# A windowed-attention and feed-forward block: the softmax layout moved to the subtraction, whole bands for the last tokens, one value projection per 128 tokens, steps placed anew

**Profiler page.** How to read it: one execution, slowest core, us unless ns; L and a number is a source line. 1 busy time by engine, 2 the same in 40 slices (tenths; PEclk the granted TensorE clock), 3 DMA queues, 4 the chain that set the end, 5 groups by cost and what they waited for, 6 DMA issues and landing times.

```text
span 229.0 us, 3740 instructions; the slowest of 8 cores (222.8 to 229.0 us)
## 1 busy us (share of the span) xinstructions
PE 174.4 (76%) x1354; PEld 101.0 (44%) x1354; DVE 148.9 (65%) x222; ACT 153.6 (67%) x120; POOL 143.8 (63%) x103
## 2 busy tenths in 40 slices
PE   7638977775952998678598988696599768998692
PEld 6415334242510334213372531463236656794591
DVE  3389698899999699999369999573135601212202
ACT  2059999795979999699999999999700531010020
POOL 5659999899789999979959999993000000000000
PEclk9795599999995899999999999999679999555589
DMA  5999269037993500000144000032400046000000
GB/s 123 250 336 290 65 117 152 1 92 157 195 173 95 183 3 1 0 3 0 30 105 166 0 4 1 0 72 49 181 0 3 11 113 152 3 23 0 0 3 23
DMA packets 15251, 18.18 MB, mean 79 GB/s; under 512 B 1376, under 2 KB 13440, under 8 KB 15232
## 3 DMA queue, kind: packets, MB, share of 16 engines
q1 hardware_dynamic: 14400, 17.23, 30.6%
q10 hardware_dynamic: 832, 0.71, 1.2%
HBM read 12.42 MB, written 5.51 MB: 78 GB/s over the span
## 4 chain that ended last, share of the span: by engine, by line
PE 24%; DVE 23%; DMA 17%; issue 17%; ACT 10%; SPq 6%; POOL 1%; DVEq 1%; ACTq 1%; POOLq 0%
DVE ring L645 11%; PE lg_ps L917 8%; DMA band<-band_scratch 6%; ACT ring L429 5%; DMA band_scratch<-E_ 4%; DMA now<-features 3%; SPq L339 3%; PE lt_ps L964 3%; DMA group_w<-strain_pack 3%; PE turn_ps L939 3%; ACT E_ L456 3%; DVE lt_ps L637 2%; DVE now_ps L667 2%; ACT L456 2%; PE now_ps L950 1%
## 5 line engine op out<-in xcount | busy, mean ns | idle before, releaser
L577 POOL TENSOR_TENSOR ring<-past,now 128x896 f32<-128x896 f32 (+7 forms) x64 | 125.3, 2001 | 3.3 <-DVE now L624 2.6
L429 ACT ACTIVATE ring<-ring,posb 128x2048 f32<-128x2048 f32 (+7 forms) x64 | 117.1, 1894 | 1.9 <-POOL ring L577 1.9
L645 DVE TENSOR_TENSOR ring<-past,now_ps 128x1152 f32<-128x1152 f32 (+7 forms) x64 | 80.5, 1276 | 4.8 <-DMA now<-features 2.0
L917 PE MATMUL lg_ps<-ring,small 128*32 128x512 f32 (+14 forms) x512 | 67.1, 625 | 13.0 <-ACT ring L429 13.0
L592 POOL TENSOR_TENSOR rstd<-ve,minus_half 128x1 f32<-128x1 f32 x8 | 4.4, 555 | 71.6 <-DVE ve L752 71.6
L917 PEld LDWEIGHTS lg_ps<-ring,small 128*32 128x32 f32 x512 | 12.6, 115 | 38.2 <-ACT ring L429 18.8
L447 ACT ACTIVATE th<-lt_ps,half_bias 128x256 f32<-128x256 f32 x16 | 7.5, 467 | 17.7 <-DVE lt_ps L637 17.7
L939 PE MATMUL turn_ps<-ident,band 128*128 128x128 f32 x48 | 9.6, 328 | 6.5 <-DMA band<-band_scratch 6.0
L723 DVE COPY pt_sb<-turn_ps 128x512 f32<-128x512 f32 x12 | 8.2, 686 | 9.1 <-PE turn_ps L939 9.1
L1064 PE MATMUL sum_ps<-w,hT 128*128 128x256 f32 x48 | 12.6, 412 | 1.0 <-ACT hT L471 1.0
L939 PEld LDWEIGHTS turn_ps<-ident,band 128*128 128x128 f32 x48 | 7.0, 210 | 13.6 <-DMA band<-band_scratch 8.7
(11 more groups left out here) (144 smaller groups left out, 241.5 us busy)
## 6 DMA issues: line engine op xcount, KB each, us to landing
band<-band_scratch SPq DMA_DIRECT2D x6, 512.0 KB, 4.9
band_scratch<-E_ SPq DMA_DIRECT2D x4, 512.0 KB, 11.1
past<-features SPq DMA_DIRECT2D x4, 512.0 KB, 11.4
band_scratch<-E_ SPq DMA_DIRECT2D x28, 64.0 KB, 2.4
w<-w1T SPq DMA_DIRECT2D x1, 1024.0 KB, 10.4
w<-w2T SPq DMA_DIRECT2D x1, 1024.0 KB, 14.1
past<-features SPq DMA_DIRECT2D x4, 256.0 KB, 7.0
band<-band_scratch SPq DMA_DIRECT2D x4, 256.0 KB, 4.7
```

What stands on the lines that cost most here:

```text
L429: nc.scalar.activation(v, v, ACT.Gelu, bias=posb[:, u:u + 1]).then_inc(gelu_done, 1)
L577: nc.gpsimd.tensor_tensor(to, before, at, ALU.subtract).then_inc(diff_pool, 1)
L645: nc.vector.tensor_tensor(to, before, at, ALU.subtract).then_inc(diff_dve, 1)
L917: ins = nc.tensor.matmul(lg_ps[r % 2][32 * hg:32 * hg + 32, :].rearrange("p (h t) -> p h t", h=HPG)[:, :, lo:P], wlog[:, s, :], ring[:, g ...
```

**Starting point.**

- time, median of 2 runs: 233.31 us (233.0 to 233.62)
- the profiled execution's own time: 230.86 us
- its span, slowest core (core 1): 229.0 us (other cores 222.8 to 227.8)
- busy: PE / DVE / ACT / POOL: 174.4 / 148.9 / 153.6 / 143.8 us
- ScalarE busy in 80 to 160 us, by stretches of 20 us: 18.16, 19.48, 20.00, 19.89 us
- GpSimd busy in the same stretches: 19.01, 17.01, 20.00, 16.40 us
- granted clock of TensorE: 180 to 190, 190 to 200, 200 to 210, 210 to 220 us: 1.00, 0.79, 0.50, 0.52
- ScalarE table load ahead of the last exponentials: 1.28 us, from 179.28 us

**Computes.**

```python
# x (8, 512, 256); 16 heads of 16; a window of 64 positions for each token
disp = (x @ W_disp.T) by head;  val = (x @ W_val.T) by head
strain = disp_win - disp[:, :, :, None, :]              # (B, NH, T, 64, 16)
fused = strain @ strain_fused_w.T + strain_fused_b
bond_feats, damage_feats = fused[..., :BD], fused[..., BD:]
bond_logits = gelu(bond_feats + pos_feat) @ bond_out_w.T
damage = sigmoid(gelu(damage_feats) @ damage_out_w.T + damage_out_b)
weights = softmax(where(cmask, bond_logits - damage * 10.0, -inf))
out = einsum('bhtw,bhtwd->bhtd', weights, val_win)      # windowed values
x = layernorm(x + out @ c_proj_w.T)
h = gelu(x @ ternary(W1).T + b1)
x = layernorm(x + h @ ternary(W2).T + b2)
```

**Modification.**

- The subtraction of the maximum writes to `E_` in the permuted order, and the exponential is taken in place, over contiguous elements. For the last block VectorE subtracts one half of the tokens and GpSimd the other.
- The last block's band is skewed by eight DMAs of one queue, loaded whole, turned in four groups of 128 tokens and copied out to four places. Three groups of block 2's band are turned into the banks of `now_ps`.
- The values are projected once per 128 tokens, and DMAs from SBUF to SBUF fill the blocks that are shifted by 64 tokens.
- A one-element Exp is issued when the last gelu of the units is done, a one-element Gelu at step 78.
- At the start all rows of `group_w` and `small` go by one queue, and the small projection `posb` comes after that of the past features.
- Dummy matmuls stand at one place in place of two, and nearly all stages are issued at other steps.

```diff
 ALL = TB * UNITS
 
 TURN_AT = 2
-TANH_AT = (3, 9)
-COMBINE_AT = (4, 3)
-MASK_AT = (4, 15)
-
-EARLY_MAX_AT = 1
-MAX_AT = (5, 6, 6, 7)
-SUB_AT = (4, 7, 6)
-EXP_AT = (7, 9, 9, 10)
-BAND_AT = ((11, 11, 11), (12, 13, 13), (14, 14, 14), (15, 15, 15))
-COPY_AT = ((12, 13, 13), (13, 14, 14), (14, 15, 14), (15, 16, 16))
-WEIGH_AT = ((13, 14, 14), (15, 14, 15), (16, 15, 17), (16, 17, 17))
-LAST_BAND_AT = (10, 10, 10, 10, 16, 16, 21, 21)
-LAST_COPY_AT = (12, 12, 12, 12, 17, 17, 23, 25)
-LAST_WEIGH_AT = (11, 11, 12, 12, 21, 21, 22, 22)
-ATTN_AT = (16, 18, 19, 26)
-TURN_ATTN_AT = (17, 18, 19, 25)
-ATTN_OUT_AT = (18, 19, 19, 30)
-RESIDUAL_AT = (18, 19, 19, 7)
-PROJECT_AT = (19, 19, 22, 27)
-STATS_AT = (20, 20, 23, 30)
-NORM_AT = (21, 21, 25, 31)
-TOKENS_AT = (22, 21, 23, 30)
-TOKENS_OUT_AT = (22, 23, 26, 32)
-HIDDEN_BIAS_AT = ((22, 23, 24, 25), (25, 24, 24, 23))
-HIDDEN_AT = ((24, 23, 24, 31), (25, 24, 24, 32), (25, 24, 26, 32), (25, 25, 26, 35))
-GELU_AT = ((25, 25, 27, 27), (26, 26, 29, 29))
-FEED_BIAS_AT = (26, 25, 25, 29)
-FEED_AT = ((26, 25, 26, 36), (26, 26, 27, 37))
-FEED_STATS_AT = (27, 27, 29, 38)
-RESULT_AT = (28, 27, 32, 40)
+TANH_AT = (3, 6)
+COMBINE_AT = (4, 5)
+MASK_AT = (4, 6)
+
+EARLY_MAX_AT = 0
+MAX_AT = (5, 6, 6, 6)
+SUB_AT = (5, 6, 5, 7)
+EXP_AT = (7, 9, 8, 9)
+BAND_AT = ((11, 11, 11), (13, 13, 12), (14, 14, 13), (15, 15, 15))
+COPY_AT = ((13, 13, 11), (14, 14, 14), (15, 15, 14), (16, 16, 16))
+WEIGH_AT = ((14, 14, 14), (16, 15, 15), (17, 17, 16), (17, 17, 16))
+LAST_BAND_AT = (20, 21, 21, 21)
+LAST_COPY_AT = (17, 19, 21, 20)
+LAST_WEIGH_AT = (21, 21, 21, 22)
+ATTN_AT = (18, 18, 20, 28)
+TURN_ATTN_AT = (19, 18, 17, 25)
+ATTN_OUT_AT = (18, 19, 21, 28)
+RESIDUAL_AT = (19, 18, 17, 5)
+PROJECT_AT = (19, 19, 18, 28)
+STATS_AT = (21, 20, 26, 32)
+NORM_AT = (22, 21, 27, 34)
+TOKENS_AT = (24, 20, 23, 31)
+TOKENS_OUT_AT = (23, 22, 29, 37)
+HIDDEN_BIAS_AT = ((24, 23, 24, 24), (26, 23, 27, 24))
+HIDDEN_AT = ((25, 23, 28, 34), (26, 23, 28, 37), (26, 23, 28, 38), (26, 25, 30, 38))
+GELU_AT = ((26, 24, 25, 34), (27, 26, 26, 38))
+FEED_BIAS_AT = (26, 24, 30, 27)
+FEED_AT = ((26, 25, 34, 38), (26, 27, 35, 39))
+FEED_STATS_AT = (27, 27, 41, 39)
+RESULT_AT = (30, 29, 45, 40)
 LAST = 40
-FILL_AT = {2: 5, 6: 6}
-DISP_AT = {1: 1, 2: 7, 3: 10}
+GELU_SET_AT = 14
+FILL_AT = {28: 5}
+DISP_AT = {1: 1, 2: 6, 3: 10}
 FEAT_AT = {0: 2, 1: 2, 2: 10, 3: 13}
 FEAT_PARTS = ((1, 2), (2, 4))
-VALUES_AT = (15, 17, 19, 21)
-ABS_AT = (1, 2, 5, 6)
-TOTAL_AT = 6
-TERN_AT = (10, 15, 16, 17, 18, 23, 25, 28, 29, 32, 33, 39)
+VALUES_AT = (16, 17, 20, 23)
+ABS_AT = (0, 1, 3, 5)
+TOTAL_AT = 5
+TERN_AT = (10, 14, 15, 17, 20, 22, 26, 28, 30, 32, 33, 38)
 DVE_HEADS = 9
 POOL_HEADS = NH - DVE_HEADS
+HEADS = (9, 9, 9, 9)
 SPARE = (3 * HPG - DVE_HEADS) * P
 
...
@@ -246,6 +249,16 @@
 
             return (slice(0, 2), slice(2, 4)) if b == TB - 1 else (slice(0, QB),)
 
+        def weights(q):
+            return E_[:, q, :].rearrange("p q (w h) -> p q h w", h=HPG)
+
+        def weights_free(eng, b):
+
+            if b:
+                eng.wait_ge(skew_out[(b - 1) % 2], 32 * HG * ((b - 1) // 2 + 1))
+            else:
+                eng.wait_ge(scratch_zero, 64)
+
         def offsets(first, last):
+        def now_bank(n):
+            return now_ps[:, HPG * n:HPG * (n + 1), :].rearrange("p h t -> p (h t)")
+
         def band_bank(b, n):
 
             if b == TB - 1:
-                bank = lg_ps[0][:] if n == 3 else now_ps[:, HPG * n:HPG * (n + 1), :].rearrange("p h t -> p (h t)")
-                return bank
+                return lg_ps[0][:] if n == 3 else now_bank(n)
+            if b == TB - 2 and n < 3:
+                return now_bank(n)
             return turn_ps[:]
 
-        def last_part(j):
-
-            return band_bank(TB - 1, j % HG)[:, 2 * P * (j // HG):2 * P * (j // HG + 1)]
-
-        def last_turned(j):
-            return pt_sb[:].rearrange("p a h t -> p (a h t)")[:, 2 * P * (j % HG):2 * P * (j % HG + 1)]
+        def last_turned(n):
+
+            return pt_sb[:, n, :, :] if n < 2 else ring[:, (ALL - SLOTS + n - 2) % SLOTS, 0:HPG, :]
+
+        def last_turned_free(eng, n):
+
+            if n < 2:
+                eng.wait_ge(pv_done, HG * (TB - 1))
+            else:
+                eng.wait_ge(slot_used, ALL - SLOTS + n - 1)
 
...
 
         def features_ready(eng, b):
 
@@ -346,9 +367,9 @@
         def _(sp):
             tokens = xT.rearrange("(c p) t -> p c t", p=P)
             sp.dma_start(xp[:, :, W:W + P], tokens[:, :, 0:P]).then_inc(x_in, 16)
-            for hg in range(2):
+            for hg in range(HG):
                 group_rows(sp, hg)
-            sp.dma_start(biases[:], bias_rows).then_inc(rows_in, 16)
+            sp.dma_start(small[:], small_pack).then_inc(small_in, 16)
...
                                  E_[:].rearrange("p a n -> p (a n)")).then_inc(scratch_zero, 16)
 
 
-            def load_half(half):
-                sp.wait_ge(last_skew[half], 16 * HG)
-                sp.wait_ge(pt_full, HG * (TB - 1))
-                n = HG // PARTS
-                for part in range(PARTS):
-                    sp.dma_start(
-                        band[W * half:W * (half + 1), n * part:n * (part + 1), :, :].rearrange("p g s h -> p (g s h)"),
-                        scratch[1, W * half:W * (half + 1), part * ROW // PARTS:(part + 1) * ROW // PARTS]).then_inc(
-                        last_band[half], 16)
+            def shift_values(n):
+
+                sp.wait_ge(v_evac, n + 1)
+                sp.dma_start(V1[W:P, 2 * n, :, :], V1[0:W, 2 * n + 1, :, :]).then_inc(v_shift, 16)
+                if n < TB - 1:
+                    sp.dma_start(V1[0:W, 2 * n + 2, :, :], V1[W:P, 2 * n + 1, :, :]).then_inc(v_shift, 16)
 
             def load_bands(b):
-                sp.wait_ge(skew_out[b % 2], 32 * HG * (b // 2 + 1))
+                if b == TB - 1:
+                    sp.wait_ge(last_skew, 32 * HG)
+                else:
+                    sp.wait_ge(skew_out[b % 2], 32 * HG * (b // 2 + 1))
                 n = HG // PARTS
                 for part in range(PARTS):
 
@@ -399,19 +420,22 @@
                     sp.dma_start(now[f, :, (first - 1) * P:(last - 1) * P],
                                  feat[:, DVE_HEADS:NH, first * P:last * P]).then_inc(now_in[first], 16)
             sp.wait_ge(scratch_zero, 64)
+            for n in range(2):
+                shift_values(n)
             for b in range(TB):
                 if b >= 2:
 
                     for part in range(PARTS):
                         sp.wait_ge(band_in[part], 16 * (b - 1))
                 if b == TB - 1:
-                    skew(sp, b, 0, last_skew[0])
                     for half in range(2):
-                        load_half(half)
+                        skew(sp, b, half, last_skew)
                 else:
                     for half in range(2):
                         skew(sp, b, half, skew_out[b % 2])
-                    load_bands(b)
+                load_bands(b)
+                if b < 2:
+                    shift_values(b + 2)
                 if b >= 1:
                     store(b - 1)
             store(TB - 1)
...
             def exponentials(b):
-                if b:
-                    act.wait_ge(skew_out[(b - 1) % 2], 32 * HG * ((b - 1) // 2 + 1))
-                else:
-                    act.wait_ge(scratch_zero, 64)
                 for q in token_halves(b):
-                    act.wait_ge(sub_done, 2 * b + q.stop // 2)
-                    nc.scalar.activation(E_[:, q, :].rearrange("p q (w h) -> p q h w", h=HPG), logit[:, q, :, :],
-                                         ACT.Exp).then_inc(exp_done, (q.stop - q.start) // 2)
+                    if b == TB - 1 and q.start == 0:
+                        act.wait_ge(first_sub, 1)
+                    else:
+                        act.wait_ge(sub_done, b + 1)
+                    e = E_[:, q, :].rearrange("p q n -> p (q n)")
+                    nc.scalar.activation(e, e, ACT.Exp).then_inc(exp_done, (q.stop - q.start) // 2)
 
             def last_turned_act(j):
                 act.wait_ge(pt_full, HG * (TB - 1) + j + 1)
-                if j >= HG:
-                    act.wait_ge(pv_done, HG * (TB - 1) + j - HG + 1)
-                else:
-                    act.wait_ge(pv_done, HG * (TB - 1))
-                nc.scalar.copy(last_turned(j), last_part(j)).then_inc(pt_act, 1)
+                last_turned_free(act, j)
+                nc.scalar.copy(last_turned(j).rearrange("p h t -> p (h t)"), band_bank(TB - 1, j)).then_inc(pt_act, 1)
...
-
             act.dma_start(wd[:],
                           dispT.rearrange("(c p) n -> p c n", p=P)).then_inc(disp_in, 16)
-            act.dma_start(small[:], small_pack).then_inc(small_in, 16)
-            for hg in range(2, HG):
-                group_rows(act, hg)
+            act.dma_start(biases[:], bias_rows).then_inc(rows_in, 16)
             act.wait_ge(zeros_done, 1)
```

(169 more changed lines are left out.)

16 lines of the change are left out of this document (3 added, 13 removed).

**Outcome.** New time over old: 0.907, so faster.

The kernel after takes 211.84 us (median of 12 runs, 208.82 to 213.83), the kernel before 232.69 us (10 runs, 230.44 to 234.72). The ratio is 0.907, 95% interval 0.902 to 0.913: 9.3% faster, where 5% was forecast, and outside the range of 214 to 228 us.

The account below looks back on a forecast made before the run. ScalarE, with GpSimd close behind, was taken to set the pace until about 165 us, then one dependent chain of blocks 2 and 3. Gains 2 + 2 + 1 + 7 = 12 us gave 221 us from 233.3, 8 in 10 between 214 and 228.

Parts of the forecast that it names:

- the largest term: From the last block's first turned band to the reciprocal, 15.4 us: four turns and weighings need 8 us, 7 us gained.
- the stretch behind it: From the last reciprocal to the end: the 21.7 us stay, with 0 to 3 us to gain from the clock.
- The comparison of 3.60 with 1.11 us: Last block's weighings, each writing one half of the partitions, took 3.60 us; block 2's alternating halves 1.11 us.
- The first three terms: Ahead of the last block's turned band: 2 us from exponentials, 2 us from block 2, 1 us in the last block.
- 2 us for the exponentials: First part, in place and contiguous: ScalarE gains 1.1 us in each of three blocks; GpSimd nearly as full, so 2 us.
- 2 for block 2's earlier band and its banks: Block 2's exponentials issued one unit earlier, its band turned into banks awaiting no copy: last logits some 2 us sooner.
- 1 in the way to the last band: Last block: no 1.28 us table load, shorter exponentials, against eight skewing DMAs one after another; 1 us gained.
- The strongest way to the other side: GpSimd's subtraction lengthens as much as exponentials gain, block 2's feed-forward delays the last band: 234 us; no separate chance given.

**Why the prediction was too small.**

The forecast was a gain of 12 us in four terms, 221 us; the gain was 20.9 us. The direction and the places were right; the largest term was too small by 4 us, and the stretch behind it, for which the sum had nothing, gave 3.8 us.

**Main cause.** The last block of 128 tokens was handled in two halves and is now handled whole. That part alone, put into the kernel before, took it from 230.61 to 220.55 us (ratio 0.953), about half of the gain; with ten dummy matmuls behind the last projection as well (ten records in the trace, five instructions) it took 217.76 against 230.18 us (ratio 0.944; the whole change has 0.907). The stretch it acts on went from 15.4 to 4.2 us on the slowest core (12.7 to 4.1 in the median core). Here is that stretch in the chain of waits of a median core of the kernel before (core 0):

```profile
189.72 1.65 PE now_ps L950 x12
191.37 0.49 PE lg_ps L950 x4
...
192.15 0.61 ACT hT L471
192.81 1.99 PE sum_ps L1064 x8
194.80 1.97 PE lt_ps L964 x32
196.77 1.63 PE now_ps L950 x12
198.40 0.48 PE lg_ps L950 x4
198.88 3.54 PE lt_ps L964 x32
202.44 0.27 DVE rden L729
```

Three things went out of it. Block 2's feed-forward and the gelu that it waits for stood between the turns and the weighing, 2.9 us (191.86 to 194.80); now TensorE does it while the band is on its way. With the clock at 1.0 a half band costs as much to turn as a whole one (2.1 us for 16 transposes of 64 tokens by 128 offsets, 1.58 + 0.48 us for 16 of 128 by 128), so one of two rounds went. And the 64 weighing matmuls fell from 1.97 + 3.54 to 2.0 us.

**The step that failed: the low clock was taken as given, and priced too high.** The prediction counted 8 us for the four turns and four weighings "even at the low clock", and let the 21.7 us behind them stay. They took 4.2 and 17.9 us: 11.1 us gained where 7 were counted, and 3.8 where none was (0 to 3 were named beside the sum). The granted clock was 1.00 in both stretches. Before, it was 0.63 on average over the first of them on the slowest core (0.72 to 0.82 on the seven others), and 0.50 for the first 10 us of the second.

Of the 4 us missed in the first stretch, the clock is the larger part and the price at the low clock the smaller. In the kernel before with the whole band and the ten dummies, two cores had the clock at 0.50 from about 1 us into the turning on (mean of the stretch 0.56 and 0.59), and the stretch took 6.9 us there, 1.1 us less than the 8 counted. TensorE of one of them:

```profile
189.53 2.44 PE L936 MATMUL now_ps<-ident,band 128*128 128x128 f32 x12 [2.47 <-DMA band<-band_scratch]
191.76 1.06 PE L936 MATMUL lg_ps<-ident,band 128*128 128x128 f32 x4
192.75 1.90 PE L954 MATMUL lt_ps<-V,pt_sb 128*64 128x17 f32 x32
194.48 1.87 PE L954 MATMUL lt_ps<-V,ring 128*64 128x17 f32 x32
```

The full clock in its place gave some 2.7 us more (6.9 to 4.2, an estimate, as these are two kernels), and 0.4 us is rounding (15.4 less 8 was counted as 7).

For the second stretch, taking the ten dummy matmuls away from the kernel after showed what kept the clock up behind the projection: on core 0 TensorE then idled 2.14 us in the layer norm, the hidden layer took 6.18 in place of 3.84 us, and the stretch to the end took 20.5 in place of 17.95 us (medians). The dummies stood in the change, and the sum had no term for them. On the way there, the quick weighing counts as well: with all matmuls of one half first, the clock fell on all eight cores (to 0.67 between 190 and 195 us on core 3, where the projection took 2.00 in place of 1.13 us). But a quick weighing is not enough by itself: with the whole band alone put into the kernel before, the clock was 0.63 to 0.66 in the first 5 us of this stretch on five of eight cores, and the end took 21.2 to 21.4 us on them (19.5 on the three others). The Trainium skill, "TensorE: Matmul & The Clock Gate", section "What's actually happening", says that a gate sets TensorE's clock by how busy the engine has recently been, at 1.2 or 2.4 GHz; the runs agree, with a granted clock of 0.50 for the hidden layer behind the idle time and of 1.00 with dummies in it.

**The comparison of 3.60 with 1.11 us mixed two causes.** The prediction put a weighing of 3.60 us against one of 1.11 us and blamed the order of the halves. Core 0 of the kernel before has the first of its two rounds at clock 1.0 and the second at 0.5: 2.04 and 3.59 us in the timeline, for 32 matmuls each (1.97 and 3.54 in the chain above). So the order costs a factor of 1.8 (2.04 to 1.11) and the clock as much again (3.59 to 2.04). With the order changed alone, all heads of one half first, 16 matmuls took 1.11 us and the stretch 5.74 in place of 4.10 us; with the halves swapped every four heads it took only 4.50 us, since matmuls of the two halves then still ran side by side. The Trainium skill, "TensorEngine Tiling (Array Packing)", section "Key Properties", says that different tiles of the array can load weights and multiply in parallel; the trace agrees, as two column tiles of 64 give 32 matmuls in 1.11 us where one tile gives 16.

**The first three terms held in sum, in part by luck.** Counted were 2 us for the exponentials, 2 for block 2's earlier band and its banks, and 1 in the way to the last band: 5 us. Measured on the slowest core: 4.4 us at the last logits and 0.8 us behind them. The 0.8 us are 2.0 us gained up to the first skewing DMA (from the last logits 7.1 us before, 5.1 after: no table load, shorter exponentials) less 1.3 us lost from there to the turned band (10.1 us before, 11.4 after), for which nothing was counted. The exponential of 1024 columns took 1.06 us, about as forecast. With the permutation put back into it the last logits came about 2 us later, a difference as large as that between kernels with the same program up to there (166.0 to 168.1 us), but the way from there to the band was 1.0 us shorter, as the permuting subtractions are the slower ones (1.09 for 0.69 us on VectorE, 1.88 for 1.55 us on GpSimd); in the time no gain is resolved (ratio 0.924, 0.912 to 0.936, against 0.918, 0.910 to 0.925, of a kernel that by its stretches differs from the one after by 0.4 us). By the stretches this part, the first named in the change, brought 1 to 1.5 us.

**The strongest way to the other side** was that block 2's feed-forward would hold up the last band, and that GpSimd's slower subtraction would cost what the exponential gained. The first did happen, on a small scale. In the kernel after TensorE turns the band the moment the feed-forward ends, on all eight cores. On the slowest core the first of the band's two loads had then been there for 0.3 us (issued at 181.57, landed 4.9 us later, turned from 186.75 us), on the seven others for 0.8 to 1.8 us. The feed-forward was late because the hidden layer of block 2 went in part at the low clock. The lines are the slowest core before and the slowest core after:

```profile
178.96 1.50 PE L1071 MATMUL lg_ps<-ident,ones 128*128 128x128 f32 x12
180.30 0.61 PE L1002 MATMUL lg_ps<-ident,xp 128*128 128x128 f32 x4
181.81 0.44 PE L1019 MATMUL turn_ps<-ident,xt 128*128 128x128 f32 x2 [0.91 <-DVE xt L757]
...
182.77 2.05 PE L1041 MATMUL sum_ps<-x1T,w 128*128 128x128 f32 x16 [0.30 <-DVE x1T L762]
```

```profile
173.98 0.61 PE L1027 MATMUL lg_ps<-ident,xp 128*128 128x128 f32 x4
176.53 0.44 PE L1044 MATMUL turn_ps<-ident,xt 128*128 128x128 f32 x2 [1.94 <-DVE xt L779]
...
177.89 3.22 PE L1066 MATMUL sum_ps<-x1T,w 128*128 128x128 f32 x16
```

Before, dummy matmuls stood in the wait for block 2's layer norm, and the first half of its hidden layer took 2.05 us on all eight cores. The change took them out; TensorE then idled 1.94 us, the clock was 0.50 from 178 to 180 us, and that half took 2.96 to 3.33 us. That the missing dummies are the reason is what the two traces suggest and not shown: they were not put back alone, and with the permutation back in the exponential six of eight cores had that half in 1.95 us without them. The gains did not shrink to nothing all the same: the way from the last logits to the band was not longer than before (16.5 against 17.25 us on the slowest core). The slower subtraction on GpSimd came in small: 0.26 us for 1024 columns, where the exponential gained 1.04.

**What stays open.** Of the 4 to 5 us by which the last logits came earlier (4.4 on the slowest core, 5.2 in the medians) about 2 are the exponentials; the other 2 to 3 belong to the steps placed anew, the bands of block 2 in three more banks, the values once per 128 tokens or the start, which were not tried one by one. Nor was it found why the kernel after has the clock at 1.0 in the first 5 us from the reciprocal on, where the kernel before with the whole band has 0.63 to 0.66 on five cores. The traces show two differences ahead of it, of which neither was changed alone: in the kernel after TensorE goes from the feed-forward into the turns without a wait, where the other waits 0.6 to 1.1 us for the band on all eight cores; and only the kernel after has had its low clock just before, in block 2's hidden layer (one core of the variant with the halves swapped every four heads had neither the wait nor that low clock, and kept 1.00 through the projection and the hidden layer).

**What to carry to other kernels.**

In the chain at a kernel's end, price TensorE's work at both granted clocks, and see whether the change fills or opens the idle time ahead of it: ten dummy matmuls (five instructions, 1.3 us) in a wait for the layer norm were worth 2.5 us in the last stretch, and the wait for the layer norm of the block before, from which the change took its dummies, was followed by a hidden layer that took over 1 us longer. Splitting a last block in halves to start earlier pays only if the halves cost half: here turning half a band cost as much as a whole one at full clock, and other work of an in-order engine fell in between. Before one slow group of matmuls is set against a quick one, find a core where both ran at the same clock.

**What the runs showed of the hardware.**

- Matmuls with 64 output partitions: those that write partitions 0 to 63 and those that write 64 to 127 run side by side, 32 in 1.11 us, while 16 of one half alone take 1.11 us (counts of trace records, two for each fp32 matmul). The order may alternate in runs of four heads (eight records) and still cost only 0.4 us for 64.
- At the low clock (granted 0.50 in place of 1.00) 64 such matmuls with the halves in turn took 3.6 us in place of 2.0, and 32 of one half 3.6 us in place of 2.0.
- With the clock at 1.0 a transpose of 64 tokens by 128 offsets takes as long as one of 128 by 128: 16 in 2.1 us either way. At 0.50 the 16 small ones still took 2.1 us, and the 16 large ones, with the clock low for all but the first microsecond, 3.2 us.
- A write in permuted order costs every engine something, each differently: 128x512 took 1.09 for 0.69 us on VectorE, 1.88 for 1.55 us on GpSimd (with VectorE at work beside it in both), and on ScalarE 1.11 for 0.63 us.
